# Moving the causal mask of the second attention from TensorE to VectorE, and the subtraction of the maximum to GpSimd

**Trace summary.** The page is one execution under the profiler, slowest core; times in us unless marked ns, Lnnn a source line. Parts: engine busy times, 40 slices in busy tenths (PEclk is TensorE's granted clock), DMA queues, the critical chain, the costliest instruction groups (busy, mean ns, idle before and its releaser), DMA issues. The chain is left out here.

```text
span 1582.5 us, 40751 instructions
## 1 busy us (share of the span) xinstructions
PE 1389.2 (88%) x14506; PEld 1183.9 (75%) x14506; DVE 1078.6 (68%) x2471; ACT 967.7 (61%) x3419; POOL 401.8 (25%) x444
## 2 busy tenths in 40 slices
PE   3509999999929999999998899999999999956669
PEld 2407888888719999999997788888888888844445
DVE  5407888888627877777775566667767676636887
ACT  1107999999815544544443677777767767725654
POOL 5603444444411111221220132222322222220000
PEclk9759999999959999999999999999999999977865
DMA  6210001100000000000000000000000000000002
GB/s 213 91 45 15 28 27 33 33 27 27 1 14 8 14 13 7 13 13 7 13 7 1 1 2 2 0 0 0 0 0 0 0 0 0 0 1 0 0 24 71
DMA packets 17380, 29.69 MB, mean 19 GB/s; under 512 B 2737, under 2 KB 7919, under 8 KB 17330
## 3 DMA queue, kind: packets, MB, share of 16 engines
q1 hardware_dynamic: 15794, 26.50, 5.4%
q0 software_dynamic: 1536, 2.53, 0.6%
HBM read 24.07 MB, written 3.74 MB: 18 GB/s over the span
## 5 line engine op out<-in xcount | busy, mean ns | idle before, releaser
L1131 ACT ACTIVATE f_silu<-f_psD 128x228 f32<-128x228 f32 x256 | 92.2, 360 | 189.7 <-PE f_psD L259 188.3
L799 DVE TENSOR_REDUCE a_rmax<-a_psS 114x8 f32<-114x912 f32 x128 | 141.7, 1107 | 78.7 <-PE a_psS L506 76.1
L701 ACT ACTIVATE a_E<-a_E,a_exp_scale 114x114 f32<-114x114 f32 x512 | 191.6, 382 | 0.4 <-DVE a_E L805 0.4
L773 POOL TENSOR_TENSOR a_E<-a_E,a_rinv 114x912 f32<-114x912 f32 x64 | 109.3, 1710 | 285.8 <-DVE a_rinv L813 285.8
L833 DVE TENSOR_TENSOR a_qkT_low<-a_psM,a_qkT_high 128x456 f16<-128x456 f32 (+1 forms) x192 | 118.7, 625 | 63.0 <-ACT a_qkT_high L667 53.1
L1248 DVE TENSOR_TENSOR f_hid<-f_silu,f_psW 128x228 f32<-128x228 f32 x256 | 99.8, 390 | 82.2 <-ACT f_silu L1131 65.1
L701 ACT ACTIVATE f_x<-f_x 114x114 f32<-114x114 f32 x512 | 144.1, 290 | 0.0
L257 PE MATMUL f_psU<-f_late_high,f_hid_high 128*114 128x256 bf16 x512 | 141.6, 277 | 0.4 <-DVE H L1268 0.3
L257 PE MATMUL a_psM<-a_xT_high,a_late_high 128*128 128x228 f16 x512 | 136.6, 267 | 4.6 <-DVE a_xT_low L833 4.6
L259 PE MATMUL f_psU<-f_late_high,f_hid_low 128*114 128x256 bf16 x512 | 139.5, 273 | 0.0
L258 PE MATMUL f_psU<-f_late_low,f_hid_high 128*114 128x256 bf16 x512 | 139.5, 273 | 0.0
(11 more groups left out here) (240 smaller groups left out, 4225.6 us busy)
## 6 DMA issues: line engine op xcount, KB each, us to landing
a_next_piece<-f_late_dram SPq DMA_DIRECT2D x16, 256.0 KB, 2.8
a_after_piece<-a_late_dram SPq DMA_DIRECT2D x16, 256.0 KB, 3.0
f_next_piece<-a_late_dram SPq DMA_DIRECT2D x16, 256.0 KB, 2.7
f_x<-patches_dram SPq DMA_DIRECT2D x11, 333.0 KB, 5.3
out_dram<-H SPq DMA_DIRECT2D x32, 114.0 KB
H<-tok_rows SPq DMA_DIRECT2D x32, 37.0 KB
raw_f_gate<-f_gate_dram SPq DMA_DIRECT2D x1, 768.0 KB, 4.2
raw_f_up<-f_up_dram SPq DMA_DIRECT2D x1, 768.0 KB, 5.7
```

What stands on the lines that cost most here:

```text
L701: m = act.activation(E[d][0:S, n, :], E[d][0:S, n, :], ACT.Exp, scale=scale, accum_out=rsum[d][0:S, n:n + 1])
L773: pool.tensor_tensor(E[d][0:S], E[d][0:S], rinv[d][0:S, :].unsqueeze(2).to_broadcast([S, 8, S]), ALU.mult).then_inc(scaled, 1)
L799: dve.tensor_reduce(rmax[d % 2][0:S, :], psS[0:S, :, 0:S], AX.X, ALU.max).then_inc(max_done, 1)
L1131: act.activation(act_s[j % 2][:].rearrange("p s k -> p (s k)"), psD[j % 2][:, 0:PAIR], ACT.Silu).then_inc(silu_done, 1)
```

**Timings so far.**

| | before |
|---|---|
| median of 3 runs | 1583.91 us |
| the profiled execution's own time | 1584.31 us |
| span of its profile | 1582.5 us |
| TensorE busy (matmul) | 1389.2 us, 88% |
| VectorE busy | 1078.6 us, 68% |
| ScalarE busy | 967.7 us, 61% |
| GpSimd busy | 401.8 us, 25% |

**Reference program.**

```python
    def _L1_attn_ref(x_q, w_q, w_k, w_v, w_o):
        ...
        q = jnp.einsum('ntc,hdc->nhtd', x_q, w_q)
        k = jnp.einsum('ntc,hdc->nhtd', x_q, w_k)
        v = jnp.einsum('ntc,hdc->nhtd', x_q, w_v)
        a = jnp.einsum('nhtd,nhsd->nhts', q, k) / math.sqrt(q.shape[3])
        t = a.shape[2]
        causal_forbidden = jnp.arange(t)[:, None] < jnp.arange(t)[None, :]
        a = jnp.where(causal_forbidden[None, None], -jnp.inf, a)
        a = jax.nn.softmax(a, axis=3)
        y = jnp.einsum('nhts,nhsd->nthd', a, v).reshape(a.shape[0], t, -1)
        return y @ w_o
```

**Change tried.** The first attention keeps its instructions. In the second, TensorE no longer writes the mask; the first of three products of each head starts its sum. VectorE adds the mask while it moves the scores from the banks to `E`, and then takes the maxima from `E` in SBUF; GpSimd subtracts them in place. `rmax` has four buffers in place of two. TensorE writes the next scores once the masked copy of the last is made. The lists of all engines, and the order of the shared banks, are rewritten.

```diff
-    rmax = [sb(name + f"rmax{k}", [P, 8], F32) for k in range(2)]
+    rmax = [sb(name + f"rmax{k}", [P, 8], F32) for k in range(2 if twin else DUOS)]
...
-        ORDER = [("v", 0), ("v", 1), ("v", 2), ("oT", 1), ("v", 3), ("xT", 0), ("xT", 1), ("proj", 0), ("qk", 0), ("qk", 1), ("oT", 2),
-                 ("qk", 2), ("qk", 3), ("oT", 3), ("qk", 4), ("qk", 5), ("proj", 1), ("qk", 6), ("qk", 7), ("oT", 0)]
+        ORDER = [("v", 0), ("oT", 1), ("v", 1), ("v", 2), ("v", 3), ("xT", 0), ("proj", 0), ("xT", 1), ("oT", 2),
+                 ("qk", 0), ("qk", 1), ("qk", 2), ("oT", 3), ("qk", 3), ("qk", 4), ("qk", 5), ("qk", 6), ("proj", 1),
+                 ("qk", 7), ("oT", 0)]
...
-                    pe.wait_ge(sub_done, p.val(DUOS, d))
-                for e in range(2):
+                    pe.wait_ge(sub_done if twin else masked_done, p.val(DUOS, d))
+                for e in range(2 if twin else 0):
                     pe.matmul(psS[0:S, 4 * e:4 * e + 4, 0:S], identb[0:S, 0:S], mask[0:S], start=True, stop=False,
                               skip_group_check=True)
...
-                                          start=False, stop=(i == 3 and n == len(passes) - 1), skip_group_check=True)
+                                          start=(n == 0 and not twin),
+                                          stop=(n == len(passes) - 1 and (i == 3 or not twin)), skip_group_check=True)
...
             def slot64(p):
                 shared(p, "v", 0)
+                scores(p, 0)
+                shared(p, "oT", 1)
                 shared(p, "v", 1)
-                scores(p, 0)
+                turn(p, 2, back=True)
                 shared(p, "v", 2)
-                shared(p, "oT", 1)
                 shared(p, "v", 3)
                 scores(p, 1)
                 shared(p, "xT", 0)
-                turn(p, 2, back=True)
+                shared(p, "proj", 0)
                 shared(p, "xT", 1)
-                shared(p, "proj", 0)
+                shared(p, "oT", 2)
+                turn(p, 3, back=True)
+                scores(p, 2)
                 shared(p, "qk", 0)
                 shared(p, "qk", 1)
-                shared(p, "oT", 2)
-                turn(p, 3, back=True)
+                scores(p, 3)
                 shared(p, "qk", 2)
-                scores(p, 2)
+                turn(p, 0)
+                shared(p, "oT", 3)
                 shared(p, "qk", 3)
-                shared(p, "oT", 3)
                 shared(p, "qk", 4)
-                scores(p, 3)
                 shared(p, "qk", 5)
-                turn(p, 0)
+                shared(p, "qk", 6)
                 shared(p, "proj", 1)
+                shared(p, "qk", 7)
                 turn(p, 1)
-                shared(p, "qk", 6)
-                shared(p, "qk", 7)
                 shared(p, "oT", 0)
...
+                exps(p, 2)
+                copy_out(p, "qk", 7)
+                pT_copy(p, 1)
+                copy_out(p, "oT", 0)
                 exps(p, 3)
-                copy_out(p, "qk", 6)
-                copy_out(p, "qk", 7)
-                copy_out(p, "oT", 0)
-                pT_copy(p, 1)
...
+            def subtract(p, d):
+                if twin or ended(p):
+                    return
+                pool.wait_ge(max_done, p.val(DUOS, d + 1))
+                pool.tensor_tensor(E[d][0:S], E[d][0:S], rmax[d][0:S, :].unsqueeze(2).to_broadcast([S, 8, S]),
+                                   ALU.subtract).then_inc(sub_done, 1)
...
             def slot(p):
                 if not (p.last or ended(p)):
                     norm.root(pool, p.shift(1))
+                subtract(p, 0)
                 scale_rows(p, 3, back=True)
+                subtract(p, 1)
                 scale_rows(p, 0)
...
+                subtract(p, 2)
                 scale_rows(p, 1)
+                subtract(p, 3)
...
+                else:
+                    dve.wait_ge(masked_done, p.val(DUOS, d + 1))
+                    dve.tensor_reduce(rmax[d][0:S, :], E[d][0:S], AX.X, ALU.max).then_inc(max_done, 1)
+
+            def mask_scores(p, d):
+                if ended(p):
+                    return
                 dve.wait_ge(scores_done, p.val(DUOS, d + 1))
-                dve.tensor_reduce(rmax[d % 2][0:S, :], psS[0:S, :, 0:S], AX.X, ALU.max).then_inc(max_done, 1)
+                dve.tensor_tensor(E[d][0:S], psS[0:S, :, 0:S], mask[0:S, 0:1, :].to_broadcast([S, 8, S]),
+                                  ALU.add).then_inc(masked_done, 1)
...
             def slot64(p):
+                mask_scores(p, 0)
                 moments(p)
+                largest(p, 0)
+                aggregate(p)
+                low_half(p, "oT", 1)
                 inverse(p, 3, back=True)
-                aggregate(p)
-                largest(p, 0)
-                subtract(p, 0)
                 rows(p)
-                low_half(p, "oT", 1)
+                mask_scores(p, 1)
                 largest(p, 1)
+                residual(p, 0)
                 low_half(p, "xT", 0)
+                inverse(p, 0)
                 low_half(p, "xT", 1)
-                subtract(p, 1)
-                residual(p, 0)
+                mask_scores(p, 2)
+                largest(p, 2)
                 low_half(p, "oT", 2)
+                inverse(p, 1)
                 low_half(p, "qk", 0)
+                mask_scores(p, 3)
                 low_half(p, "qk", 1)
-                largest(p, 2)
-                inverse(p, 0)
-                subtract(p, 2)
                 low_half(p, "qk", 2)
+                low_half(p, "oT", 3)
                 low_half(p, "qk", 3)
-                low_half(p, "oT", 3)
-                inverse(p, 1)
+                low_half(p, "qk", 4)
                 largest(p, 3)
-                subtract(p, 3)
-                low_half(p, "qk", 4)
                 residual(p, 1)
...
```

More of the change, by code:

```diff
@@ L395, in attention @@
     scores_done, max_done, sub_done, exp_done = (sem(name + n) for n in ("scores_done", "max_done", "sub_done", "exp_done"))
+    masked_done = None if twin else sem(name + "masked_done")
     inv_done, scaled, turned, pT_done = (sem(name + n) for n in ("inv_done", "scaled", "turned", "pT_done"))
@@ L735, in slot64 @@
                 copy_out(p, "v", 0)
+                copy_out(p, "oT", 1)
                 copy_out(p, "v", 1)
+                pT_copy(p, 2, back=True)
                 copy_out(p, "v", 2)
-                copy_out(p, "oT", 1)
+                copy_out(p, "v", 3)
                 exps(p, 0)
-                copy_out(p, "v", 3)
                 copy_out(p, "xT", 0)
-                pT_copy(p, 2, back=True)
                 copy_out(p, "xT", 1)
+                exps(p, 1)
+                copy_out(p, "oT", 2)
+                pT_copy(p, 3, back=True)
                 copy_out(p, "qk", 0)
                 copy_out(p, "qk", 1)
-                copy_out(p, "oT", 2)
-                pT_copy(p, 3, back=True)
-                exps(p, 1)
                 copy_out(p, "qk", 2)
                 copy_out(p, "oT", 3)
+                pT_copy(p, 0)
                 copy_out(p, "qk", 3)
-                exps(p, 2)
-                pT_copy(p, 0)
                 copy_out(p, "qk", 4)
                 copy_out(p, "qk", 5)
+                copy_out(p, "qk", 6)
+                exps(p, 2)
+                copy_out(p, "qk", 7)
+                pT_copy(p, 1)
+                copy_out(p, "oT", 0)
                 exps(p, 3)
-                copy_out(p, "qk", 6)
-                copy_out(p, "qk", 7)
-                copy_out(p, "oT", 0)
-                pT_copy(p, 1)
             slot = slot16 if twin else slot64
@@ L797, in largest @@
                     return
+                if twin:
+                    dve.wait_ge(scores_done, p.val(DUOS, d + 1))
+                    dve.tensor_reduce(rmax[d % 2][0:S, :], psS[0:S, :, 0:S], AX.X, ALU.max).then_inc(max_done, 1)
+                else:
[4 more added lines that the diff above has]
+                    return
                 dve.wait_ge(scores_done, p.val(DUOS, d + 1))
-                dve.tensor_reduce(rmax[d % 2][0:S, :], psS[0:S, :, 0:S], AX.X, ALU.max).then_inc(max_done, 1)
+                dve.tensor_tensor(E[d][0:S], psS[0:S, :, 0:S], mask[0:S, 0:1, :].to_broadcast([S, 8, S]),
+                                  ALU.add).then_inc(masked_done, 1)
             def subtract(p, d):
@@ L953, in slot64 @@
                 low_half(p, "qk", 7)
+                inverse(p, 2)
                 low_half(p, "oT", 0)
                 final_rows(p)
-                inverse(p, 2)
             slot = slot16 if twin else slot64
```

**After the run.** The kernel now needs 1.3% more time.

The changed kernel takes 1606.57 us (median of 4 runs, 1604.39 to 1608.14) against 1584.4 us for the kernel before (median of 4 runs, one more than ahead): ratio 1.0134, 95% interval 1.0116 to 1.0152, wholly above 1. It is 22 us slower, where 25 us faster was forecast.

A forecast was written before the change was run, and what follows sets the result against it. The prediction took TensorE to bound the second attention. From 1583.9 us it took 28 us for the removed mask matmuls and added 3 us for the last pair, about 1559 us, range 1552 to 1575.

The forecast's parts named there:

- TensorE bounds the stage, so removing the mask matmuls moves the end: Second attention: TensorE busy throughout two 50 us stretches, so only instructions taken from it, or waits before it, move the end.
- 0.38 to 0.48 us a group, 24 to 31 us in all: Two mask matmuls opening each group of eight heads: TensorE time saved by removing them, over 64 groups; ceiling 31 us.
- VectorE does the same count of passes, GpSimd has room: Second attention: VectorE's pass count stays; GpSimd gains four passes per pair, 6.8 us, and has room for them.
- TensorE stays fed in the middle pairs: Middle pairs: a group's chain from scores to exponentials grows about 1.7 us, yet TensorE was expected not to wait.
- The strongest way to the other side: Longer chain or ScalarE's late fourth exponentials delay shared-bank copies; TensorE waits over 2 us per pair, about 1588 us; slower: 0.10.
- About +3 us in the last pair: Last pair: no next pair's projections hide the longer chain and later fourth exponentials, adding about 3 us.
- the 28 us of the sum: Gain entered for removing the mask matmuls in the second attention, from an estimate of 24 to 31 us.

**Why the prediction was wrong.**

**The main cause.** The change puts a GpSimd pass of 1.71 us, the subtraction of the first group's maximum, directly behind GpSimd's computation of the next pair's inverse deviations, with a scaling of 1.76 us behind it. VectorE's two passes that normalise the next pair's rows wait for those same deviations, so they start at the same moment, and they take as long as GpSimd's two: 3.50 us together, where they take 0.73 us free. TensorE needs the normalised rows next and stands for 2.96 us in every middle pair. With one added wait that starts GpSimd's subtraction after the rows, and nothing else changed, the two passes took 0.73 us and the kernel 1567.98 us instead of 1606.57 us. This collision costs 38.6 us; without it the change is faster than the kernel before by 1.1%.

**"TensorE bounds the stage, so removing the mask matmuls moves the end."** Right. With this collision and a second, smaller one gone (it is told below), the kernel took 1561.06 us, a pair lasts 31.07 us against 32.71 us before, and TensorE is busy throughout the 50 us from 1100 us on. Issuing the mask matmuls again in that kernel, whose scores then overwrite what they write, cost 19.7 us.

**"0.38 to 0.48 us a group, 24 to 31 us in all."** The lower end was right per group: with the matmuls issued again a middle pair took 1.55 us more, 0.39 us for each of its four groups. The total was too high, as 19.7 us came back when the matmuls did: thirteen middle pairs account for all of it, and at the two ends of the stage the matmuls cost under 1 us together.

**"VectorE does the same count of passes, GpSimd has room."** This is the step that failed. The durations of the moved passes were right (1.10 us for the add, 1.10 us for the maximum, 1.71 us for GpSimd's subtraction), but room was judged by busy time, GpSimd at 12 to 14 us of 50, and GpSimd's new passes were priced at nothing for VectorE, as if the two ran independently. The runs showed VectorE's normalising passes at 3.50 us in place of 0.73 us beside them. The trace before had the sign: the same normalising pass took 405 ns into the last block's buffer and 848 ns on average into this attention's, and the latter ran beside a GpSimd scaling that began right behind the inverse deviations. The old order had one such GpSimd pass there and TensorE came to the rows later than they were ready; the new order has two, and TensorE issues its last scores at 1118.40 us and then stands until the rows are ready, at about 1121.5 us.

**"TensorE stays fed in the middle pairs."** Wrong by 2.96 us a pair for that reason. The books of a middle pair agree: 32.71 us before, less the 1.64 us by which a pair is shorter with both collisions gone, plus 2.96 us of wait, is 34.03 us, and 34.10 us was measured.

**The strongest way to the other side.** A wait of over 2 us in every pair came true, 2.96 us, though its 1588 us lies 18.6 us under the measured time. The reason did not: it blamed the longer chain of the softmax and the late exponentials, which would hold back copies out of the shared banks. Neither showed: with the subtraction started later still, by the added wait, TensorE waited only 0.2 us for the rows and 0.2 us for their transposed halves in a pair. The wait came from rows that aren't part of the softmax at all.

**"About +3 us in the last pair."** From the last of the normalising passes into `a_xn` to the last one into the quantised layer's input the kernel took 73.5 us before and 75.6 us after, but that stretch holds the end of one more pair and its collisions: with both gone it took 72.5 us, and 72.8 us with the mask matmuls issued as well. So the longer chain lengthened nothing that shows, and no run isolates it further.

The second collision, GpSimd's scaling beside the two passes into the last block's input, held these to 2.02 us instead of 0.74 us. Releasing that scaling after them brought the kernel from 1567.98 to 1561.06 us, 1.5% faster than before and 2 us from the 1559 us that were forecast for the change itself. That nearness is in part luck: of the 23.9 us gained the mask matmuls account for 19.7 us, not the 28 us of the sum, the 3 us of the last pair did not show, and about 4 us come from what else the change rewrites.

The Trainium skill describes what was seen, on the page "SBUF — State Buffer", section "Who interferes with whom": VectorE's second pair of SBUF ports is GpSimd's only one, a `tensor_scalar` from SBUF to SBUF can run in a two-port mode that takes both pairs, when its operands meet the conditions for it, and "whoever issues first gets the shared pair for the whole instruction; the other fully blocks". The trace agrees: GpSimd's subtraction began first, at 1117.94 us against 1118.01 us, and the passes lasted as long as GpSimd's two, 3.50 us against 0.73 us. Whether they are shut out for the whole of each isn't shown: the first pass took 1.79 us and so ended about 0.15 us after the subtraction, sooner than the 0.41 us that it takes alone. The same section says that a VectorE instruction with at most one SBUF input, outside the two-port modes, doesn't contend; this agrees with the mask's add, which reads scores from the banks and took 1.09 us beside a GpSimd pass of the changed kernel. That the ports, and no other shared part, are what holds the passes isn't isolated by any run here.

**What to carry to other kernels.**

Before work moves to an engine with idle time, look in the trace at what runs beside the place where it lands: an instruction whose mean is far above its shortest record (848 ns against 405 ns here) may already be held by a neighbour, and busy time doesn't tell, since held time counted as busy here. Follow each held instruction to who waits for it; two passes that TensorE waits for were worth more (38.6 us) than all the matmuls that the change removed (19.7 us). Where one engine's result releases another engine, don't let the first engine start a long pass on SBUF at that very moment: one wait that let 0.73 us of VectorE go first, and started GpSimd 0.9 us later, was worth 38.6 us.

**What the runs showed of the hardware.**

- A VectorE `tensor_scalar` of 114x256 in 32 bits from SBUF to SBUF took 0.41 us alone and 1.79 us on average when GpSimd passes of 1.71 to 1.76 us over SBUF ran at the same time. The held time shows as the instruction's own duration, not as idle time: VectorE's busy total fell by 55.8 us, with the same instructions, when GpSimd's passes were moved away.
- Not every VectorE instruction is held: in the changed kernel the mask's add out of the banks took its usual 1.09 us at 1130.85 us, inside a GpSimd pass of 1129.79 to 1131.50 us:

```profile
1130.85 1.09 DVE L823 TENSOR_TENSOR a_E<-a_psS,mask 114x912 f32<-114x912 f32 x1
...
1129.79 1.71 POOL L783 TENSOR_TENSOR a_E<-a_E,a_rmax 114x912 f32<-114x912 f32 x1 [2.35 <-DVE a_rmax L817]
```
